# Scattering the messages of layer L3 into two tables of sums instead of four

**Profile.** How to read it: one execution, slowest core, us unless ns; L and a number is a source line. 1 busy time by engine, 2 the same in 40 slices (tenths; PEclk the granted TensorE clock), 3 DMA queues, 4 the chain that set the end, 5 groups by cost and what they waited for, 6 DMA issues and landing times. The chain is left out here.

```text
span 11077.2 us, 193953 instructions
## 1 busy us (share of the span) xinstructions
PE 6723.7 (61%) x42486; PEld 4380.7 (40%) x42486; DVE 6737.7 (61%) x20836; ACT 3130.7 (28%) x10411; POOL 5879.5 (53%) x5392
## 2 busy tenths in 40 slices
PE   5666663666662377878787881122556666666664
PEld 2433432444442167777777770000222222222222
DVE  3566663455553378888888882444326666666664
ACT  1000001100000034444444440000115555555553
POOL 2666663466663056666656660000308888888883
PEclk6777776566665589999999995555557777777776
DMA  2444444233335433333333331344337878787886
GB/s 63 122 122 122 122 125 126 75 103 103 104 103 96 41 96 103 103 102 103 104 102 103 104 102 40 113 131 131 40 114 141 144 143 144 142 144 142 144 143 155
DMA packets 1104345, 1234.73 MB, mean 111 GB/s; under 512 B 336129, under 2 KB 914012, under 8 KB 1103910
## 3 DMA queue, kind: packets, MB, share of 16 engines
q0 software_dynamic: 341248, 698.20, 31.1%
q1 hardware_dynamic: 561638, 430.32, 13.9%
q10 hardware_dynamic: 201408, 105.67, 3.5%
HBM read 769.58 MB, written 467.24 MB: 112 GB/s over the span
## 5 line engine op out<-in xcount | busy, mean ns | idle before, releaser
L947 PE MATMUL psum<-L3e_prod,L3e_S 128*128 128x480 f32 x1616 | 1166.7, 842 | 931.3 <-ACT L3e_msg L909 886.7
L793 POOL DMA_INDIRECT agg<-L3e_msg,L3e_idx x808 | 1310.1, 1621 | 246.3 <-issue 215.2
L1252 POOL DMA_INDIRECT msg_Gs<-table_s,msg_mi x808 | 802.7, 993 | 1170.6 <-DMA msg_y<-direction 985.2
L547 POOL DMA_INDIRECT L0u_G<-table_short,L0u_mi x912 | 902.2, 989 | 705.2 <-ACT L0u_mi L630 373.0
L547 POOL DMA_INDIRECT L1u_G<-table_short,L1u_mi x912 | 872.5, 957 | 590.9 <-issue 260.7
L1512 PE MATMUL psum<-msg_wl,msg_RT 128*128 128x256 f32 (+2 forms) x4848 | 1137.4, 371 | 1.3 <-ACT msg_RT L1418 1.2
L784 POOL DMA_INDIRECT L3e_G<-table,L3e_mi x808 | 805.7, 997 | 519.9 <-DVE L3e_mi L815 271.3
L1253 POOL DMA_INDIRECT msg_Gd<-table_d,msg_mi x808 | 866.7, 1073 | 273.6 <-issue 273.6
L947 PEld LDWEIGHTS psum<-L3e_prod,L3e_S 128*128 128x128 f32 x1616 | 388.2, 273 | 1418.0 <-issue 1212.8
L1512 PEld LDWEIGHTS psum<-msg_wl,msg_RT 128*128 128x128 f32 (+1 forms) x4848 | 911.6, 197 | 71.0 <-ACT msg_RT L1418 12.6
L909 ACT ACTIVATE L3e_msg<-psum 128x480 f32<-128x480 f32 x808 | 457.5, 566 | 1131.6 <-DMA agg<-L3e_msg,L3e_idx 1111.3
(11 more groups left out here) (423 smaller groups left out, 16608.8 us busy)
## 6 DMA issues: line engine op xcount, KB each, us to landing
partial<-L0u_acc SPq DMA_DIRECT2D x228, 320.0 KB, 2.3
values<-msg_U ACTq DMA_DIRECT2D x202, 320.0 KB
L3e_row<-in_src_row SPq DMA_DIRECT2D x202, 256.0 KB
partial_count<-L1u_acc SPq DMA_DIRECT2D x228, 226.0 KB, 2.3
att_V<-values ACTq DMA_DIRECT2D x456, 80.0 KB, 1.9
att_V<-values SPq DMA_DIRECT2D x456, 80.0 KB, 1.9
L0u_at<-in_tile SPq DMA_DIRECT2D x912, 32.0 KB
msg_at<-in_attr SPq DMA_DIRECT2D x202, 130.0 KB
```

What stands on the lines that cost most here:

```text
L547: pool.indirect_dma_start(G[m][:, j, :], None, table, bass.IndirectOffsetOnAxis(mi[m][:, j:j + 1], 0)).then_inc(gathered[m], 16)
L793: pool.indirect_dma_start(agg[t], bass.IndirectOffsetOnAxis(idx[b][:, t:t + 1], 0), msg[t][:, :], None, compute_op=ALU.add).then_inc(added ...
L947: nc.tensor.matmul(AGG[t % 2][:, 0:msg_w], Sk[b][:, t, :], prod[t][:, :], start=True, stop=True).then_inc(s["agg_ready"], 1)
L1252: pool.indirect_dma_start(Gs[b][:, t, :], None, table_s, bass.IndirectOffsetOnAxis(mi[b][:, t:t + 1], 0)).then_inc(gathered[b], 16)
```

**Timings so far.**

| what | before |
|---|---|
| median of 3 runs | 11082.73 us (11078.56 to 11083.88) |
| the profiled execution's own time | 11078.93 us |
| its span in the profile | 11077.2 us |
| GpSimd busy | 5879.5 us (53%) |
| VectorE busy | 6737.7 us (61%) |
| TensorE matmul busy | 6723.7 us (61%) |
| ScalarE busy | 3130.7 us (28%) |
| first and last start of an L3 scatter | 8320.9 and 10912.0 us |

**Task.**

```
w   = relu(edge_feature @ W_fc1) @ W_fc2          # 224 weights an edge
xs, xv = s[dst], v[dst]                           # rows of the node table, gathered by edge
tp  = concat(w0*xs, w3*<xv,sh1>, (w1*xs)*sh1, w2*xv, w4*cross(xv,sh1))   # 480 values an edge
agg = segment_sum(tp, src, num_segments=N) / 32   # edges are not in order of src
out_s, out_v = agg_s @ W_out_s + skip_s, agg_v @ W_out_v + skip_v
x   = x + concat(silu(out_s[:, :64]), sigmoid(out_s[:, 64:96]) * out_v)
```

**Modification.** Two tables of sums are left of four. A tile's scatter goes to table `t % 2`, and a scatter now also waits until the one two places before it, which went into the same table, has landed. `node_pre` clears two tables, and `node_post` reads two back and adds them with one addition instead of three.

```diff
+TABLES = 2
@@ edge_pass, GpSimd
                         pool.wait_ge(added[t], summed + 16 * g)
+                        pool.wait_ge(added[(t + TABLES) % TG], summed + 16 * (g + (0 if t < TABLES else 1)))
                         pool.sem_inc(T["past"], 1)
-                        pool.indirect_dma_start(agg[t], bass.IndirectOffsetOnAxis(idx[b][:, t:t + 1], 0), msg[t][:, :],
+                        pool.indirect_dma_start(agg[t % TABLES], bass.IndirectOffsetOnAxis(idx[b][:, t:t + 1], 0), msg[t][:, :],
                                                 None, compute_op=ALU.add).then_inc(added[t], 16)
@@ node_post
-    loads = NB * COPIES if in_runs else COPIES
+    loads = NB * COPIES if in_runs else TABLES
@@
-        per = (7 if attr else 6) if gated else 11
+        per = ((7 if attr else 6) if gated else 11) - (0 if in_runs else 2)
@@ SyncE
-                    for q in range(COPIES):
+                    for q in range(TABLES):
                         rows = agg[q][0:S.node_rows, :].rearrange("(t p) f -> p t f", p=P)
                         sp.dma_start(part[q][:, :, :], rows[:, bass.ds(g * NB, NB), :]).then_inc(s["in_loaded"], 16)
@@ VectorE
-                    c.link(nc.vector.tensor_tensor(part[0][:, :, :], part[0][:, :, :], part[1][:, :, :], ALU.add))
-                    c.link(nc.vector.tensor_tensor(part[2][:, :, :], part[2][:, :, :], part[3][:, :, :], ALU.add))
-                    c.link(nc.vector.tensor_tensor(total[:, :, :], part[0][:, :, :], part[2][:, :, :], ALU.add))
+                    if in_runs:
+                        c.link(nc.vector.tensor_tensor(part[0][:, :, :], part[0][:, :, :], part[1][:, :, :], ALU.add))
+                        c.link(nc.vector.tensor_tensor(part[2][:, :, :], part[2][:, :, :], part[3][:, :, :], ALU.add))
+                    c.link(nc.vector.tensor_tensor(total[:, :, :], part[0][:, :, :], part[2 if in_runs else 1][:, :, :], ALU.add))
@@ build
-        agg = [dram(f"agg{q}", [S.agg_rows, MSG]) for q in range(COPIES)]
+        agg = [dram(f"agg{q}", [S.agg_rows, MSG]) for q in range(TABLES)]
```

**Forecast.** The prediction took GpSimd's issuing to bound the L3 edge pass: 323 us of added waits, less 30 us ahead of the pass and 33 us after it, gave +260 us, so 11,340 us, range 11,230 to 11,470 us.

**After the run.** Run time went up by 4.5%.

| what | before | after |
|---|---|---|
| median, same session | 11082.84 us (4 runs) | 11580.48 us (4 runs, 11569.45 to 11592.16) |
| ratio | | 1.045, 95% interval 1.0433 to 1.0467 |
| span in the profile | 11077.2 us | 11572.9 us |
| start of the first L3 scatter | 8320.9 us | 8298.2 us |
| start of the last L3 scatter | 10912.0 us | 11440.9 us |

The change makes the kernel slower by 498 us. The two spans differ by 495.7 us, and three stretches make that up: 22.7 us less ahead of the pass, 551.6 us more in it (2591.1 to 3142.7 us), 33.2 us less behind it.

What follows compares the result with a forecast made beforehand.

Steps and rivals of the forecast that it cites:

- right in sign: Whole kernel: predicted slower, chance 0.94, against 0.04 for faster and 0.02 for no change.
- The step on which engine is the limit: L3 edge pass: GpSimd bounds it, issuing four gathers and four scatters back to back in each of 202 groups.
- The step on where the wait shows: L3 group: third and fourth scatters and following gathers move by 1.7 us; nothing is added at the next group's first scatter.
- 1.6 us were forecast: L3 edge pass: added time per group, taken a little under the 1.7 us shift; over 202 groups 323 us.
- the third scatter at 5.5 us after the first: L3 group: the third scatter waits for the first's landing and starts at about 5.5 us instead of 3.8.
- a little shorter with fewer in flight: L3 scatters: landing, 5.6 us at the median, may shorten a little, so 1.6 us a group was taken.
- The terms given back: Ahead of the pass, half the clearing saves about 30 us; after it, additions save 26.6 us and first load 6 us.
- The strongest other side: L3 scatters: landing mostly queueing, under 4 us alone; waits cost next to nothing, time about 11,020 us; given little chance.
- the spread on which it put this aside: L3 scatters: the landing's own spread on this kernel was said to speak against mostly queueing; no figure given.

**Why the prediction was wrong in size, and right in sign.**

**What cost the time.** The new wait alone. In each group of four scatters (DMAs that add 128 rows of messages to a table of sums) GpSimd, the engine that set the pace, must let the first scatter land before it issues the third: 578.0 us of standing still in the profile after, 201 times. Of these about 60 us are the ordinary gaps of 0.3 us; the other 518 us are most of the 551.6 us by which the stretch of the scatters grew. With them goes 0.24 us a group, 48 us, by which the fourth scatter starts later behind the third, because in some groups it has to wait for the second's landing. With the four tables kept and only this wait added, the kernel took 11681.4 us against 11088.3 us. With the two tables kept and two gathers put between the pairs of scatters, it took 11185.9 us. So writing to two tables has no cost of its own that shows; what costs is a landing that the issuing engine has to wait out.

The Trainium skill, "DMA: Bandwidth & Descriptors", "Rules for kernel authors", says that an accumulating DMA reads its destination and writes it later, that another write landing in between is lost, and that one must wait for the earlier DMA's semaphore. By that rule two scatters that go into one table and can name the same rows need this wait between them; no run here shows the loss, only the wait's price.

**The step on which engine is the limit** (GpSimd issues back to back, one group in 12.75 us) was right: before, no gap ahead of a scatter was over 0.3 us, and with the wait GpSimd's busy share in the pass fell from 81% to 67% while the time of a group rose from 12.86 to 15.60 us.

**The step on where the wait shows** (third scatter delayed, the fourth and the gathers shifted along, nothing at the next group's first) was right: 2nd to 3rd went from 1.97 to 4.61 us, 3rd to 4th from 1.88 to 2.12 us, the rest from 7.09 to 6.94 us. Sum: +2.73 us a group, where 1.6 us were forecast; 202 groups turn the difference into some 230 us.

**The step that failed: the third scatter at 5.5 us after the first.** It started 6.54 us after it. The mechanism was the one forecast; the term for the wait was too small. Two parts were missing.

1. GpSimd doesn't go on at the landing (the moment at which the scatter has been carried out and its semaphore says so). ScalarE, which wants the buffer back, waits for the same landing and starts after 5.78 us, which is taken for the landing here, GpSimd 0.76 us later still, with hardly any spread (0.76 to 0.77 us from the tenth to the ninetieth percentile). Over 202 groups that is 154 us. With four tables and only the fourth scatter waiting, for the first, the same sum came out (6.28 + 0.75 = 7.03 us), and that kernel took 11328.6 us, 240 us more than before. What the 0.76 us consist of no run here tells.
2. The landing was taken from the median of all 808 scatters, 5.6 us, and "a little shorter with fewer in flight" was taken off. The median did get shorter, 5.1 us. But the third and fourth scatters, for which nobody on GpSimd waits, got it (4.89 and 5.05 us), while the first went from 5.29 to 5.78 us. That is 0.28 us over the 5.5 us of the forecast, some 57 us over 202 groups. What stretches its landing is SyncE's loads for a later group (396 KB, of them 256 KB of key rows). In the kernel before the key rows were issued 1.88 us behind the first scatter at the median, in the kernel after 1.45 us. Among the groups of the kernel after, the first scatter landed after 6.24 us in the 34 where they came 1.1 to 1.3 us behind it and after 5.28 us in the 18 where they came 1.7 to 1.8 us behind. In the kernel before it landed after 6.25 us in the 28 groups where they came 1.5 to 1.7 us behind and after 4.93 us in the 63 where they came 1.8 to 2.0 us behind. At 1.5 to 1.7 us the kernel after had 5.57 us, so their distance is not all that sets it.

   With the key rows loaded twice the first scatter landed after 6.67 us and the kernel took 11797.8 us; with the loads held back until two scatters had landed it landed after 4.80 us and the kernel took 11448.1 us; there the loads were issued from 0.65 us ahead of the fourth scatter to 0.42 us behind it, and it was the fourth that landed late, after 6.44 us instead of 5.05 us. The Trainium skill, "DMA: Bandwidth & Descriptors", "Issuing engines are not separate DMA queues", says that DMAs started by different engines run on the same 16 DMA engines and interleave; the two runs agree, with 132 us less where the loads were held and 217 us more where the key rows came twice.

**The terms given back** were right behind the pass and somewhat too large ahead of it. With two tables fewer to read back the stretch behind got 33.2 us shorter (33 forecast), of it 26.6 us of additions and 6.4 us of the first read. With two tables fewer to clear VectorE's idle time ahead of the pass fell by 28.5 us, but the first scatter starts only 22.7 us earlier (30 forecast).

**The strongest other side** was a landing that is mostly queueing, under 4 us when alone. It isn't: in no kernel here was the mean landing of any of the four scatters of a group under 4.8 us where it could be read, the kernel with SyncE's loads out of the way included, and the shortest of all 808 landings was 4.7 us before and 4.4 us after. The prediction named no row for the spread on which it put this aside; these are the figures.

What stays open: what the 0.76 us are, why the first scatter lands later still (6.09 us) with the wait and four tables than with two, and how the time would be with no key-row load near any scatter at all.

**What to carry to other kernels.**

A wait for a DMA's landing, put into the program of the engine that issues back to back, costs landing plus restart minus what that engine has to issue in between (here 5.78 + 0.76 - 3.90 = 2.64 us, and the third scatter did start 2.64 us later behind the second); take the landing of the very transfer waited for, not the median of its line, and look at what the other queues issue in the microsecond or two behind it. If the wait can't be avoided, place other issues between the two: two gathers between the pairs of scatters took the added cost of a group from 2.74 to 0.80 us. Loads for later that have slack can be held until the transfer that is waited for has landed, which here was worth 132 us; they then delay another transfer, so let it be one that nobody waits for.

**What the runs showed of the hardware that was not expected.**

GpSimd's indirect DMA starts 0.76 us later than a ScalarE instruction released by the same landing (mean of 200 cases; the same 0.76 us with the wait and four tables, with key rows loaded twice and with the loads held). And a scatter of 128 rows of 1.9 KB lands after 4.8 us when SyncE's 396 KB are held until two scatters have landed, after 6.2 us when the key rows among them come 1.1 to 1.3 us behind it, though the DMA engines are busy for only 68% of the pass.
